# Partner tiles of the layer-norm phase: transposed by DMA instead of by TensorE

### What does this kernel compute?

```python
xn = layernorm(x)                        # x: 4 x 4096 x 1024
Q, K, V = heads(xn @ Wq + bq), heads(xn @ Wk + bk), heads(xn @ Wv + bv)   # 16 heads of 64
attn = softmax(Q @ K^T / 8) @ V
a = layernorm(relu(attn @ Wo + bo))
e = argmax(softmax(xn @ Wr.T))           # 8 experts, one per token
inter = gelu(xn @ 30.00:40.00 10.00, 5.69 (x52) 4.31 (x51) 4.34 (x12) 4.59 (x6) 3.63 (x4) 0.50 1.03 282[e] + b1[e])         # 1024 -> 4096
f = layernorm(inter @ Wo2 + bo2 + xn) * gamma + beta
out = x + a + f
```

### What does the change do?

The partner tile's TensorE transposes into `pb`, and ScalarE's eviction of `pb`, are left out. In their place ScalarE issues one DMA transpose per tile from `xnb` into `xnT`, behind its normalization of the own tile. The semaphore of the eviction becomes two, one for each `xnb` buffer, which each DMA raises by 16. GpSimd waits for the DMA of two tiles back before it writes `xnb` again, and TensorE's projections wait for both semaphores.

```diff
--- before.py
+++ after.py
@@ -402,7 +402,7 @@
         pa.close()
         pa = ExitStack()
         tp1 = [ps(pa, f"tp1_{j}", 1024, F32) for j in range(2)]
-        pb = ps(pa, "pb", 1024, BF16)
+        ps(pa, "unused", 512, F32)
         lgp = ps(pa, "lgp", 512, F32)
         pa.close()
         pa = ExitStack()
@@ -426,10 +426,9 @@
         s_nm = sem("s_nm")
         s_np = sem("s_np")
         s_to = sem("s_to")
-        s_tp = sem("s_tp")
         s_xf = sem("s_xf")
         s_xo = sem("s_xo")
-        s_xp = sem("s_xp")
+        s_xp = [sem(f"s_xp{j}") for j in range(2)]
         s_rp = sem("s_rp")
         s_rc = sem("s_rc")
         s_rt = sem("s_rt")
@@ -743,7 +742,7 @@
                 if i < 16:
                     ge.wait_ge(s_nr, i + 1)
                     if i >= 2:
-                        ge.wait_ge(s_tp, i - 1)
+                        ge.wait_ge(s_xp[i % 2], 16 * (i // 2))
                     ge.tensor_scalar(out=xnb[i % 2][:, :], in0=xt[(2 * i + 1) % 6][:, :],
                                      scalar1=rsa[:, 2 * i + 1:2 * i + 2], scalar2=nma[:, 2 * i + 1:2 * i + 2],
                                      op0=ALU.mult, op1=ALU.add).then_inc(s_np, 1)
@@ -1039,7 +1038,8 @@
                         te.wait_ge(s_w[0], 48)
                     met[0] = tiles_before(key)
                     te.wait_ge(s_xo, met[0])
-                    te.wait_ge(s_xp, met[0])
+                    for j in range(2):
+                        te.wait_ge(s_xp[j], 16 * ((met[0] + 1 - j) // 2))
                 for u in range(n_units(key[0])):
                     unit(key, u)
 
@@ -1058,14 +1058,6 @@
                     ins.then_inc(s_to, 1)
                 for key in todo[:1]:
                     project(key)
-                if 0 <= t < 16:
-                    te.wait_ge(s_np, t + 1)
-                    if t >= 1:
-                        te.wait_ge(s_xp, t)
-                    for kc in range(8):
-                        ins = te.transpose(pb[:, kc * 128:(kc + 1) * 128],
-                                           xnb[t % 2][:, kc * 128:(kc + 1) * 128], idb[:, :])
-                    ins.then_inc(s_tp, 1)
                 for key in todo[1:]:
                     project(key)
             for key in prologue[19]:
@@ -1358,6 +1350,9 @@
                     se.activation(out=xnf[t % 2][:, :], in_=xt[(2 * t) % 6][:, :], func=AF.Identity,
                                   bias=nma[:, 2 * t:2 * t + 1],
                                   scale=rsa[:, 2 * t:2 * t + 1]).then_inc(s_nm, 1)
+                    se.wait_ge(s_np, t + 1)
+                    se.dma_start_transpose(out=xview[:, :, T + t * 128:T + (t + 1) * 128],
+                                           in_=xnb[t % 2][:, :]).then_inc(s_xp[t % 2], 16)
                 t = i - 2
                 if 0 <= t < 16:
                     se.wait_ge(s_to, t + 1)
@@ -1365,10 +1360,6 @@
                         se.wait_ge(s_rp, t - 1)
                         se.wait_ge(s_xo, t - 1)
                     se.activation(out=xtf[t % 2][:, :], in_=tp1[t % 2][:, :], func=AF.Copy).then_inc(s_xf, 1)
-                    se.wait_ge(s_tp, t + 1)
-                    se.activation(out=xview[:, :, T + t * 128:T + (t + 1) * 128],
-                                  in_=pb[:, :].rearrange("p (k r) -> p k r", r=128),
-                                  func=AF.Copy).then_inc(s_xp, 1)
                 if i < 16:
                     se.wait_ge(s_st, i + 1)
                     se.activation(out=sdp[i % 2][:, :],
@@ -1818,7 +1809,8 @@
             ve.wait_ge(s_nm, 16)
             ve.wait_ge(s_np, 16)
             ve.wait_ge(s_to, 16)
-            ve.wait_ge(s_tp, 16)
+            for j in range(2):
+                ve.wait_ge(s_xp[j], 16 * 8)
             ve.wait_ge(s_xo, 16)
             ve.wait_ge(s_cst, 16 * 2)
             ve.wait_ge(s_sm, 16)
```

### What does the profiler show before the change?

One profiled execution on the slowest core, in us unless ns is written; L12 is line 12 of the kernel. 1 busy time (PEld: TensorE's weight loads), 2 busy tenths in 40 slices (PEclk: granted clock), 3 DMA queues, 4 the chain that ended last, 5 costly groups with the idle time before them and its releaser, 6 DMA issues.

```text
span 1700.3 us, 43911 instructions; the slowest of 8 cores (1690.6 to 1700.3 us)
## 1 busy us (share of the span) xinstructions
PE 1605.8 (94%) x16133; PEld 965.8 (57%) x16133; DVE 820.1 (48%) x1532; ACT 1274.6 (75%) x1490; POOL 577.9 (34%) x875
## 2 busy tenths in 40 slices
PE   4889999999999999999999998999899999999995
PEld 3665655564565565565555564454666666666662
DVE  5732444664343353453452453467355454546644
ACT  4769999999999999999999999996533332332220
POOL 3433333333333223223222222342444344444310
PEclk8989999999999999999999999999999999999998
DMA  8527668657656556556555558986876566665621
GB/s 233 191 39 138 132 123 146 135 94 117 95 88 93 76 74 93 76 77 89 77 75 75 77 75 151 164 163 201 263 275 216 195 204 219 210 208 189 194 104 48
DMA packets 66805, 233.37 MB, mean 137 GB/s; under 512 B 14944, under 2 KB 17632, under 8 KB 57376
## 3 DMA queue, kind: packets, MB, share of 16 engines
q0 software_dynamic: 51328, 181.72, 51.9%
q1 hardware_dynamic: 14688, 48.44, 9.0%
q10 hardware_dynamic: 576, 0.32, 0.1%
HBM read 293.34 MB, written 96.99 MB: 230 GB/s over the span
## 4 chain that ended last, share of the span: by engine, by line
PE 75%; ACT 14%; issue 4%; DVE 4%; DMA 2%; another core or an unknown queue 0%; ACTq 0%; DVEq 0%; SPq 0%; POOL 0%; POOLq 0%
PE accAB L1104 18%; PE zp L872 14%; PE yp L885 13%; ACT P L1389 13%; PE sc L1093 11%; PE fbAB L984 8%; PE fbAB L991 4%; PE yp L1248 2%; DMA xt<-xseq 2%; PE fbAB L933 1%; PE fbAB L1148 1%; PE yp L912 1%; PE fbAB L940 1%; DVE V L1544 1%; DVE tiny L1556 1%
## 5 line engine op out<-in xcount | busy, mean ns | idle before, releaser
L1389 ACT ACTIVATE P<-sc,tiny 128x1024 bf16<-128x1024 f32 x1024 | 1031.6, 1218 | 11.1 <-PE sc L1093 10.8
L1104 PE MATMUL accAB<-P,V 64*128 64x512 bf16 x4096 | 619.9, 376 | 6.0 <-issue 1.6
L772 POOL DMA_DIRECT2D w1bf<-w_c x512 | 252.4, 494 | 605.7 <-ACT P L1389 600.9
L1093 PE MATMUL sc<-QT,KT 64*128 64x512 bf16 x2048 | 404.0, 378 | 23.1 <-ACT P L1389 16.4
L1298 ACT ACTIVATE hT<-zp,b1s 128x256 bf16<-128x256 f32 (+6 forms) x256 | 118.0, 462 | 234.5 <-PE zp L872 206.7
L872 PE MATMUL zp<-xeT,w1r 128*128 128x256 bf16 (+6 forms) x2048 | 274.8, 279 | 4.5 <-ACT hT L1298 4.4
L1104 PEld LDWEIGHTS accAB<-P,V 64*128 64x128 bf16 x4096 | 225.1, 93 | 79.9 <-issue 29.3
L885 PE MATMUL yp<-wo,hT 128*128 128x512 bf16 x1024 | 257.7, 379 | 0.0
L872 PEld LDWEIGHTS zp<-xeT,w1r 128*128 128x128 bf16 x2048 | 199.6, 98 | 88.0 <-issue 5.6
L1093 PEld LDWEIGHTS sc<-QT,KT 64*128 64x128 bf16 x2048 | 124.8, 93 | 207.9 <-issue 186.3
L984 PE MATMUL fbAB<-xnT,wqkv 64*128 64x512 bf16 (+1 forms) x1664 | 223.0, 335 | 0.8 <-DVE V L1544 0.6
(11 more groups left out here) (200 smaller groups left out, 1220.2 us busy)
## 6 DMA issues: line engine op xcount, KB each, us to landing
w1bf<-w_c POOLq DMA_DIRECT2D x512, 128.0 KB, 3.4
xt<-xseq SPq DMA_DIRECT2D x32, 512.0 KB, 4.6
xr<-xseq SPq DMA_DIRECT2D x16, 512.0 KB, 5.4
wo2bf<-wo_c POOLq DMA_DIRECT2D x64, 128.0 KB, 3.3
wo<-wo2bf SPq DMA_DIRECT2D x16, 512.0 KB, 6.4
res_scr<-rt SPq DMA_DIRECT2D x13, 512.0 KB, 5.1
xn_scr<-xo SPq DMA_DIRECT2D x16, 256.0 KB, 4.6
wqkv<-wq_c POOLq DMA_DIRECT2D x8, 256.0 KB, 4.4
```

The source lines that it names most:

```text
L772: ge.dma_start(out=w1bf[k * 128 + 32 * j:k * 128 + 32 * (j + 1), :], in_=w1_h[k][32 * j:32 * (j + 1)]).then_inc(s_w1c[k % 4], 16)
L1093: ins = te.matmul(sc[n % 2][:, h * 512:(h + 1) * 512], KT[g % 2][h * 64:(h + 1) * 64, c * 128:(c + 1) * 128], QT[g % 2][h * 64:(h + 1) * 6 ...
L1104: return te.matmul(acc[h][:, :], V[(n // 128) % 2][lo:lo + 64, c * 192 + h * 64:c * 192 + h * 64 + 128], P[n % 7][lo:lo + 64, h * 512:(h + ...
L1389: se.activation(out=P[n % 7][:, :], in_=sc[n % 2][:, :], func=AF.Exp, bias=negm[g % 2][:, :], scale=0.125).then_inc(s_P, 1)
```

### How fast was the old version?

| what | value |
|---|---|
| time, median of 3 runs | 1701.54 us (1701.24 to 1702.82) |
| profiled execution, its own time | 1701.96 us |
| its span (slowest core, core 3) | 1700.3 us |
| TensorE busy | 1605.8 us (94%) |
| ScalarE busy | 1274.6 us (75%) |
| VectorE busy | 820.1 us (48%) |
| GpSimd busy | 577.9 us (34%) |

### What was predicted before the run?

No single engine was taken to bound the first hundred microseconds, the only part affected; from 30 to 40 us the DMA engines are full. 1701.5 - 6 + 12 + 4 = 1711.5 us; expected 1711 us, range 1696 to 1740.

### What happened to the run time?

Slower: a run takes 1.4% more time than it did.

| kernel | time, median | ratio to the kernel before, 95% interval |
|---|---|---|
| before | 1701.39 us (4 runs) | 1 |
| changed | 1726.12 us (4 runs) | 1.0137 (1.0117 to 1.0157) |

The change costs 24.7 us by the medians. The profiled execution of the changed kernel took 1727.53 us, with a span of 1726.0 us on core 2.

A forecast was written before the change was run, and what follows sets the result against it.

The forecast's parts named there:

- 4 us for ScalarE's issuing and its new wait: First hundred microseconds: ScalarE's issuing of the transposes and its new wait for GpSimd's tile add 4 us.
- 12 us for later input tiles: First phase: 16 small-packet transfers, estimated 41 us of all sixteen DMA engines, delay input tiles and add 12 us.
- 6 us: First phase: removing 16.3 us of ScalarE evictions and 11.8 us of TensorE transposes saves 6 us, only part being on the path.
- Latency alone costs little: Projections read a tile some three steps after its transpose is issued, so latency alone costs little; no size given.
- The strongest other way: Transfers move in large packets, under 1 us each, and hide in DMA gaps: 1696 us; chance of faster 0.22.

### Why the prediction missed its size

The forecast was a slower kernel, 1711.5 us as a sum of four terms; measured were 1726.1 us. The direction was right and the range of 1696 to 1740 us held it, but the loss is 24.7 us where 10 us were forecast. One term of the sum was far too small, ScalarE's part, and two others did not appear as such.

**The main cause.** ScalarE issues the transposes. With that one thing undone, the same 16 transposes issued by SyncE and the two buffers kept, the kernel took 1701.9 us, 1.0001 (0.9989 to 1.0013) of the kernel before. How the loss passes on shows in VectorE's wait for ScalarE's square root, which each tile's scale needs: 0.9 us in the kernel before, 15.2 us in the changed one, none with SyncE as the issuer. The move to SyncE also takes away ScalarE's wait for GpSimd's tile, and it puts the transposes into the queue of the input loads, where they land in a median of 5.5 us instead of 8.7 us; the runs don't part these three.

**Step that failed: "4 us for ScalarE's issuing and its new wait".** It is worth about 24 us, the difference between ScalarE (1726.1 us) and SyncE (1701.9 us) as the issuer. An issue takes 1.25 us on the slowest core when nothing hinders it, so 16 of them take 20 us of ScalarE where the removed evictions took 16.3 us; even unhindered it gains nothing. And while input loads fill the DMA engines, an issue holds the engine for longer: up to 3.33 us on the slowest core of the changed kernel and 9.9 us on another, 8.77 us on the slowest core with eight buffers. Behind it in ScalarE's order stand the copy of an own tile and the square root from which VectorE makes the next tile's scale, so every hold passes to all engines. The Trainium skill, "DMA: Bandwidth & Descriptors", section "Issuing engines are not separate DMA queues", says that starting DMAs on other engines only saves the time to initiate them, "which is usually small relative to the DMA itself". Issued by either engine the transposes brought the same 16,896 packets. "Usually small" does not hold here: an issue took 1.25 us against 8.7 us to landing, and up to 9.9 us while it was held, and ScalarE or SyncE as the issuer made a difference of 24 us.

**"12 us for later input tiles".** The traffic was of the estimated kind, but the estimate of 2.6 us of all engines a tile, 41 us in all, stands against 1.8 us and 28.5 us measured: the packets were about as many, and took 27 ns each instead of 40 ns. The input tiles did come later: VectorE's wait for them rose from 13.8 to 18.9 us. But with SyncE as the issuer the DMA engines were as full (share above 1.0 from 60 to 80 us), that wait was 20.4 us, and the time was that of the kernel before. And with the 16 transposes added to the kernel before, for nothing, VectorE waited 12.9 us for input tiles, no longer than without them, and the kernel still took 1728.6 us. So later input tiles are not what the 24.7 us are made of; that the traffic counts by lengthening ScalarE's issues fits the holds in the traces, but no run varied it alone. If the later tiles cost anything of their own with SyncE as the issuer, the removed work paid for it.

**"6 us" for the removed work.** With ScalarE as the issuer nothing of it is seen. With SyncE the net of removed work and added traffic is zero within 0.13%; how large the two parts are was not measured apart.

**"Latency alone costs little".** The outcome held, the reason given for it was incomplete. It looked at the projections, which read a tile three steps later, but GpSimd waits for the landing too, through its two buffers: a median landing of 8.7 us made it wait 36.0 us, and the landings are 30.5% of the chain of work that ended last from 0 to 130 us. Eight buffers removed that wait and left the time at 1726.3 us, as ScalarE's issuing now made up 23.4% of the chain's first 120 us; and added transposes for which no other engine waits, in the kernel before, cost as much (1728.6 us). So two paths of about the same length lay side by side, and both went when SyncE issued.

**The strongest other way**, large packets that hide in gaps (1696 us), did not come: the packets were small, 1,056 a tile at 27 ns.

### What carries over to other kernels?

Before a transfer is given to a compute engine's queue, price the issue as work of that engine, and look at what stands behind it in that engine's order while the DMA engines are full; here SyncE, which computes nothing and waited for the same tile anyway, took the same transposes for free. A long wait named in the profile need not be the cause: take it away alone, as the eight buffers did, and see whether the loss moves to another line. DMA transposes that merely replace well-hidden TensorE and ScalarE work gained nothing here even when issued from the right place.

### What did the runs show of the hardware?

- Issuing a DMA transpose of 128x1024 bf16 took 1.23 to 1.25 us on ScalarE's and 1.22 to 1.24 us on SyncE's queue when nothing hindered it, the first one 1.3 to 1.4 us; a plain 256 KB copy took 0.47 us.
- Issues of transposes were held for up to 8.8 us on the slowest core of the kernel with eight buffers and 7.4 us in the one with transposes for nothing, while the DMA share of the window from 30 to 40 us was 1.09; SyncE was held as well, up to 6.1 us, at no cost to the kernel; plain copies under the same loads were never held for more than 0.05 us. That a filled queue holds the larger issue is my reading; no run shows the queue itself.
- A transpose landed in 3.0 to 3.1 us after the input loads had ended, and among them in up to 17.7 us on the slowest core of the changed kernel. The Trainium skill, "VectorE: DVE Perf Modes", section "The three transpose paths", has 1309 ns for 128x128 in bf16 by DMA; the trace has no such small one, and eight such blocks in one transfer took 3.0 us, far less than eight times that figure.
- Issued from SyncE, in one queue with the loads, the same transposes landed in a median of 5.5 us instead of 8.7 us, and the two-deep ring was enough.
